# Projecting attention values with stationary weights, and turning them by DMA

### What is the reference?

```python
q = (q_input @ Wq.T + bq).reshape(B, T, 16, 128).transpose(0, 2, 1, 3)
k = q_input @ Wk.T + bk                      # B x T x 128
v = q_input @ Wv.T + bv                      # B x T x 128
mask = pos[None, :] < pos[:, None]
scores = jnp.einsum('bhtd,bsd->bhts', q, k) / sqrt(128)
attn = softmax(where(mask, scores, -1e30)) * row_valid
out = jnp.einsum('bhts,bsd->bhtd', attn, v)
x = layernorm(x + out @ Wo.T + bo)
hidden = fwht(silu(x @ W1.T) * (x @ W3.T))   # 8192 wide
x = layernorm(x + hidden @ W2.T)
```

### What does the change do?

The values are projected as the keys are: the weights are stationary and 512 positions stream by, so that the result lies with the head dimension on the partitions. VectorE adds the bias, now one number a partition, and writes bf16 to a buffer `vT`; a transposing DMA from SyncE's queue, one for each block, brings it to the values' place with the positions on the partitions. The buffers of blocks 0 to 4 are five of the ten probability buffers, so the third exponential waits for their five DMAs; blocks 5 and 7 share another buffer. The rows of the values are 144 elements apart instead of 136.

```diff
-        VW = 136
+        VW = 144
...
+        vT = [pbuf[2 + i] for i in range(5)] + [vb(O_SAFE + 2048 + i * 1024, 512) for i in (0, 1, 0)]
...
             t = 1 + 10 * (blk - 6) + 5 * v
-            return t + (4 * i // 64 if v else 4 * i // 16)
+            return t + 4 * i // 16
...
-            def v_mm(blk, i):
-
-                kt, c = i // 16, i % 16
-                m = mm(pb[v_bank(blk)][:, kt * 128:kt * 128 + 128],
-                       xtb[blk % 3][:, c * 512 + kt * 128:c * 512 + kt * 128 + 128],
-                       wvB[:, c * 128:c * 128 + 128], c == 0, c == DC - 1)
-                if i == 63:
+            def v_mm(blk, c):
+                m = mm(pb[v_bank(blk)][:], wvB[:, c * 128:c * 128 + 128],
+                       xtb[blk % 3][:, c * 512:c * 512 + 512], c == 0, c == DC - 1)
+                if c == DC - 1:
                     m.then_inc(tV, 1)
...
-                for i in range(64):
-                    v_mm(blk, i)
+                for c in range(DC):
+                    v_mm(blk, c)
...
-                if it == 0 and g == 0:
-                    e.wait_ge(vV, k + 1)
+                if it == 0 and g == 0 and k in (0, 5):
+
+                    if k == 0:
+                        e.wait_ge(dVT[0], 16 * 5)
+                    else:
+                        for blk in (5, 6, 7):
+                            e.wait_ge(dVT[blk - 4], 16)
...
             def v_out(blk):
                 e.wait_ge(tV, blk + 1)
-                e.tensor_add(vP3[:, 4 * blk:4 * blk + 4, 0:128], heads(pb[v_bank(blk)]),
-                             BVB[:].unsqueeze(1).to_broadcast([128, 4, 128])).then_inc(vV, 1)
+                if blk == 7:
+
+                    e.wait_ge(dVT[1], 16)
+                e.tensor_scalar_add(vT[blk], pb[v_bank(blk)][:], BV[:]).then_inc(vV, 1)
...
                         e.wait_ge(tQK, nn + 1)
+                        if nn == 2:
+
+                            e.wait_ge(dVT[0], 16 * 5)
...
+            def turn_values(blk):
+                e.wait_ge(vV, blk + 1)
+                e.dma_start_transpose(vP3[:, 4 * blk:4 * blk + 4, 0:128], vT[blk]
+                                      ).then_inc(dVT[max(0, blk - 4)], 16)
+
             for blk in range(8):
                 if blk >= 3:
                     e.wait_ge(tV, blk - 2)
                 src = XBT.rearrange("(c p) s -> p c s", p=128)[:, :, blk * 512:blk * 512 + 512]
                 e.dma_start(xtb[blk % 3].rearrange("p (c s) -> p c s", c=16), src
                             ).then_inc(dXTB[blk % 3], 16)
+                if blk >= 3:
+                    turn_values(blk - 3)
+            for blk in (5, 6, 7):
+                turn_values(blk)
```

More of the change, by code:

```diff
@@ L44, in build_program @@
     BKC = nc.dram_tensor("BKC", [128, 1], F32, kind="ExternalInput")
-    BVR = nc.dram_tensor("BVR", [128, 128], F32, kind="ExternalInput")
+    BVC = nc.dram_tensor("BVC", [128, 1], F32, kind="ExternalInput")
     BOR = nc.dram_tensor("BOR", [128, D], F32, kind="ExternalInput")
@@ L57, in sem @@
             return ent(nc.semaphore(name))
-        GA = ent(nc.sbuf_tensor("GA", [128, 209920], U8))
+        GA = ent(nc.sbuf_tensor("GA", [128, 210432], U8))
         CB = ent(nc.sbuf_tensor("CB", [128, 256], BF16))
@@ L62, in build_program @@
         BK = ent(nc.sbuf_tensor("BK", [128, 1], F32))
-        BVB = ent(nc.sbuf_tensor("BVB", [128, 128], F32))
+        BV = ent(nc.sbuf_tensor("BV", [128, 1], F32))
         RS = ent(nc.sbuf_tensor("RS", [128, 136], F32))
@@ L82, in build_program @@
         dWV = sem("dWV")
+        dVT = [sem("dVT%d" % i) for i in range(4)]
         dXW = [sem("dXW%d" % i) for i in range(16)]
@@ L178, in build_program @@
         O_VP = 172032
[L179 to L184, removed]
+        O_MASK = 181248
+        O_PB = 181760
+        O_AN = 192000
+        O_SAFE = 194048
+        O_BO = 198144
+        O_XTM = 206336
         O_XTB = 0
@@ L541, in beside @@
                             k_mm(blk, c)
-                    for i in range(64):
+                    for i in range(16):
                         if kv_at(blk, 1, i, safe) == nn:
@@ L773, in beside @@
                 for blk in (6, 7):
-                    if kv_at(blk, 1, 63, safe) == nn:
+                    if kv_at(blk, 1, 15, safe) == nn:
                         v_out(blk)
@@ L1144, in gpsimd_program @@
             e.dma_start(BK[:], BKC[:]).then_inc(dBK, 16)
-            e.dma_start(BVB[:], BVR[:]).then_inc(dBV, 16)
+            e.dma_start(BV[:], BVC[:]).then_inc(dBV, 16)
             e.dma_start(maskP, MASKI[:]).then_inc(dMask, 16)
@@ L1356, in _host_inputs @@
     BKCa = C(bk.reshape(128, 1))
-    BVRa = C(np.broadcast_to(bv, (128, 128)))
+    BVCa = C(bv.reshape(128, 1))
     BORa = C(np.broadcast_to(bo, (128, D)))
@@ L1390, in _host_inputs @@
             "W1S": W1S, "W3S": W3S, "W2S": W2S,
-            "BQC": BQCa, "BKC": BKCa, "BVR": BVRa, "BOR": BORa,
+            "BQC": BQCa, "BKC": BKCa, "BVC": BVCa, "BOR": BORa,
             "CONSTI": CONST, "MASKI": maskP,
```

### Where does the old version spend its time?

One profiled execution on the slowest core, in us unless ns is written; L12 is line 12 of the kernel. 1 busy time (PEld: TensorE's weight loads), 2 busy tenths in 40 slices (PEclk: granted clock), 3 DMA queues, 4 the chain that ended last, 5 costly groups with the idle time before them and its releaser, 6 DMA issues.

```text
span 1894.1 us, 31802 instructions; the slowest of 8 cores (1891.5 to 1894.1 us)
## 1 busy us (share of the span) xinstructions
PE 1877.6 (99%) x10727; PEld 943.0 (50%) x10727; DVE 722.5 (38%) x1148; ACT 490.4 (26%) x909; POOL 117.4 (6%) x207
## 2 busy tenths in 40 slices
PE   9999999999999999999999999999999999999998
PEld 4556666666644444444444444444444444444444
DVE  1112322221232250523516767763378983021112
ACT  1114889999711111111111111111110000010001
POOL 1003561110000000000000000000000000000000
PEclk9999999999999999999999999999999999999999
DMA  9766420101156222222222222224447655587554
GB/s 284 213 174 223 124 57 16 29 14 30 38 150 211 79 67 75 81 67 72 84 67 69 86 69 68 83 84 145 148 164 211 190 154 147 157 270 208 161 151 134
DMA packets 116254, 229.88 MB, mean 121 GB/s; under 512 B 37696, under 2 KB 54096, under 8 KB 112384
## 3 DMA queue, kind: packets, MB, share of 16 engines
q1 hardware_dynamic: 108848, 184.06, 33.6%
q0 software_dynamic: 5520, 32.68, 5.4%
q10 hardware_dynamic: 1728, 11.01, 1.8%
HBM read 203.60 MB, written 16.78 MB: 116 GB/s over the span
## 4 chain that ended last, share of the span: by engine, by line
PE 98%; ACT 1%; DVE 1%; issue 0%; DMA 0%; POOL 0%; SPq 0%; DVEq 0%; ACTq 0%; POOLq 0%
PE PS L402 98%; DMA GA<-XW 0%; ACT GA L1078 0%; POOL GA L1176 0%; ACT GA L1036 0%; DVE GA L758 0%; DVE GA L899 0%; DVE GA L903 0%; DVE GA L900 0%; ACT GA L1117 0%; SPq L1203 0%; DVE GA L902 0%; DVE GA L715 0%; DVE GA L915 0%; DVE GA L916 0%
## 5 line engine op out<-in xcount | busy, mean ns | idle before, releaser
L402 PE MATMUL PS<-GA 128*128 128x512 bf16 (+2 forms) x10566 | 1870.0, 338 | 7.7 <-DVE GA L704 1.6
L402 PEld LDWEIGHTS PS<-GA 128*128 128x128 bf16 x10566 | 928.8, 99 | 926.6 <-issue 23.0
L1078 ACT ACTIVATE GA<-PS 128x512 bf16<-128x512 f32 (+1 forms) x576 | 302.5, 563 | 45.1 <-PE PS L402 29.5
L1101 ACT ACTIVATE GA<-PS 128x512 f32<-128x512 f32 x128 | 76.5, 597 | 765.8 <-PE PS L402 765.8
L946 DVE TENSOR_TENSOR GA<-GA,PS 128x512 bf16<-128x512 f32 x128 | 88.0, 688 | 453.6 <-PE PS L402 453.6
L955 DVE TENSOR_TENSOR GA<-PS,GA 128x512 f32<-128x512 f32 (+1 forms) x33 | 21.9, 665 | 232.6 <-PE PS L402 232.6
L1109 ACT ACT_TABLE_LOAD x2 | 2.6, 1283 | 407.0 <-DVE LNS L984 407.0
L758 DVE TENSOR_TENSOR GA<-PS,GA 128x512 f32<-128x512 f32 x32 | 22.1, 690 | 154.7 <-PE PS L402 154.4
L1094 ACT ACTIVATE GA<-PS 128x512 bf16<-128x512 f32 x128 | 75.7, 591 | 10.5 <-PE PS L402 10.5
L1176 POOL TENSOR_TENSOR GA<-GA 128x128 bf16<-128x128 bf16 x128 | 52.6, 425 | 252.0 <-ACT GA L1078 250.2
L710 DVE TENSOR_SCALAR GA<-PS,BQ 128x512 bf16<-128x512 f32 x16 | 21.1, 1356 | 98.7 <-PE PS L402 98.7
(11 more groups left out here) (57 smaller groups left out, 365.3 us busy)
## 6 DMA issues: line engine op xcount, KB each, us to landing
GA<-W2S SPq DMA_DIRECT2D x256, 256.0 KB, 2.9
GA<-W1S SPq DMA_DIRECT2D x76, 512.0 KB, 4.1
GA<-W3S SPq DMA_DIRECT2D x76, 512.0 KB, 4.1
GA<-XBT SPq DMA_DIRECT2D x8, 2048.0 KB, 13.2
GA<-WOS ACTq DMA_DIRECT2D x4, 2048.0 KB, 24.4
GA<-XOWN POOLq DMA_DIRECT2D x8, 1024.0 KB, 7.0
X1D<-GA POOLq DMA_DIRECT2D x8, 1024.0 KB, 6.0
GA<-X1D POOLq DMA_DIRECT2D x8, 1024.0 KB, 15.0
```

Source lines behind the costliest of these rows:

```text
L402: return e.matmul(out, lhsT, rhs, start=start, stop=stop, skip_group_check=True)
L1078: e.activation(p_tile(nn)[:, c0:512], pb[score_bank(nn)][:, c0:512], AF.Exp, scale=SC).then_inc(sE, 1)
L1101: e.activation(silu[n % 2], pb[g_bank(n)][:], AF.Silu).then_inc(sSil, 1)
```

### What were the times without the change?

| | |
|---|---|
| time, median of 3 runs | 1895.04 us (1894.36 to 2285.15) |
| time of the profiled execution | 1895.61 us |
| its span on the slowest core | 1894.1 us |
| TensorE (PE) busy | 1877.6 us (99%), 10727 matmuls |
| VectorE (DVE) busy | 722.5 us (38%) |
| ScalarE (ACT) busy | 490.4 us (26%) |
| GpSimd (POOL) busy | 117.4 us (6%) |
| mean granted TensorE clock of the cores | 0.998 to 0.999 of full speed |

### Did it help?

Slower: a run takes 1.6% more time than it did.

The changed kernel takes 1925.83 us (median of 4 runs, 1925.59 to 1926.52) against 1895.01 us before: ratio 1.0164, 95% interval [1.0152, 1.0176]. It is 31 us slower, far outside the forecast range. Runs in which a whole die ran slow in either kernel are left out of every comparison and count here.

A forecast was written before the change was run, and what follows sets the result against it. The prediction took TensorE to bound the kernel; 2.5 us saved on value matmuls and 0 us added by the new DMAs gave 1895.0 - 2.5 = 1892.5 us, range 1889.0 to 1897.0 us.

The forecast's parts named there:

- TensorE bounds the kernel: Whole kernel: TensorE is 98% of the chain that ended last, so time off its stream comes off the end nearly one for one.
- the new DMAs put 0 us on the path: Eight transposing DMAs of the values: blocks 0 to 4 turned early, 5 to 7 wanted only at the sixth query group; 0 us.
- like DMAs: Earlier transposing DMAs of the kernel: 1.18 us of the queue each, landing after 2.5 us, at worst 7.4 us.
- The case against the forecast: Block 7's eviction waits for block 5's DMA, slowed by output weights: 3 us, perhaps 6, so 1895.5 to 1898.5 us.
- The gain: Value projection: 64 narrow matmuls become 16 wide ones, 3.83 to 3.52 us a block, saving 0.31 us, 2.5 us over eight.
- the eviction keeps its size: VectorE's eviction of the values was claimed to keep its size in the changed kernel.
- blocks 0 to 4 are turned in time: Values of blocks 0 to 4 were claimed to be turned long before the third exponential tile, which now waits for them.

### Why was the prediction wrong?

The kernel got 31 us slower (1925.8 against 1895.0 us) because VectorE's eviction of block 7's values waits for the transposing DMA of block 5, whose buffer it reuses. That DMA is issued at 160.15 us into the load of the output weights, lands 28.8 us later, and holds up the work behind it on VectorE, so that TensorE stands idle for 4.2 to 6.6 us. With a buffer of its own for block 7 the changed kernel took 1894.0 us. That is the main cause, and the single wait carries the whole loss: 8.4 us in every run, and 23.2 us more in most runs through a lowered clock afterwards.

- **That TensorE bounds the kernel: right.** The time for which it was kept waiting came out at the end: the wait itself cost 6.8 us.
- **That the new DMAs put 0 us on the path: wrong, and the step that failed.** It rested on like DMAs that land in 2.5 us, at worst 7.4 us; those run in the quieter stretches of attention. Of the eight new ones only the last, in such a stretch, landed in 2.4 us; the first five took 10.6 to 10.9 us, each beside a key load, and nothing waited for them. Block 5's met 8 MB of output weights and 2 MB of residual input, and its 544 small packets came through between packets of about 15 KB, in 28.8 us. With three of the four weight loads issued 15 to 20 us later it landed in 10.6 us, the wait was met in time, and the kernel took 1893.9 us.
- **The case against the forecast was named, but priced too low.** The prediction's other side was this very wait. It had the DMA landing at about 184 us and a price of 3 to 6 us, 1895.5 to 1898.5 us. The DMA landed at 188.9 us. The certain part of the price is 1902.4 - 1894.0 = 8.4 us, from the two runs of the changed kernel whose clock recovered for good; at 1902.4 us these too lie outside the range. Of this 6.8 us is the wait itself: with dummy matmuls in the idle time, which keep the clock at 1.00, the kernel took 1900.8 us. The other 1.6 us is put down to the clock's way down and back (granted 0.62 and then 0.50, or 1.2 GHz, on one core from 185 to 195 us); it is a difference between runs on two chips and not tested by itself.
- **What no part of the forecast had: the clock long after the wait.** In seven of nine runs of the changed kernel at least one pair of cores ended some 23 us late with a mean clock of 0.98; where it was profiled, the pair came back to full clock after the idle time, fell to 0.81 some 5 us later and stayed there until about 360 us. That adds 1925.6 - 1902.4 = 23.2 us. It hangs on the wait: none of 10 runs without the wait had it, none of 9 in which the DMA landed in time, none of 37 of the kernel before, but 2 of 10 of the kernel before with just such a DMA and wait added. That TensorE's idle time is what counts in the wait rests on six runs with that time filled by dummies, none of which had it. So it is a second price of the same wait, paid in some runs only, and it makes up three quarters of the measured loss.
- **The gain: right in mechanism, mis-sized.** The saving was put at 0.31 us a block and 2.5 us in all. It measures 7.02 - 6.91 = 0.11 us a block, an estimated 0.9 us over eight; the kernel without the wait is 1.0 us faster than before (0.9995, an interval that includes 1). The paces had been taken as busy time over count of a group of rows, 59.9 and 220.3 ns; from one eviction to the next they are 55.7 and 216 ns. Both were about 4 ns too high, and 64 such errors do not cancel against 16.
- **What else was said of the new work:** that the eviction keeps its size was right (0.69 us before, 0.75 us after), and so was that blocks 0 to 4 are turned in time; nothing in the trace waits for their DMAs.

The Trainium skill, "TensorE: Matmul & The Clock Gate", section "Part 1: The HAM clock gate", knows a clock of 13/16 of full speed as a limit on peak current that takes a whole die. The trace agrees with the level (0.81) but not with the reach: in the profiled execution cores 6 and 7 had it while 4 and 5 of the same die ran at 1.00.

### What carries over to other kernels?

Before a DMA is called hidden, look at what else is in flight when it is issued: its time to landing in a quiet stretch says nothing of a stretch in which large loads fill the DMA engines, and a transfer of many small packets can suffer badly there (28.8 us against 2.4 us). Find what its completion frees, here a shared buffer of 1 KB a partition, and who stands behind the one that waits for it; a buffer of its own, or large loads issued a little later, took the loss away. And an idle time of some 6 us on a busy TensorE cost far more than itself here (8.4 us in every run, 23 us more in most), so price a possible new wait with the clock that may follow it, and take a pace from the distance of two events, not from busy time over a count.

### What did the runs show of the hardware that was not expected?

- After an idle time of 4 to 7 us the granted clock could go back to 1.00, fall to 0.81 some 5 us later, and stay there for about 160 us (199 to 360 us), on two neighbouring cores together, with TensorE busy throughout, and then return to 1.00 without any further idle time. It hit one pair in most such runs, two or three pairs in others. Other cores with the same idle time were back at 1.00 within some 15 us and stayed there. Why one pair and not another was not found. The length of the idle time does not decide it: in one execution core 7 was hit after 4.2 us and core 5 was not after 6.6 us. One hint stands in the four profiled executions with the idle time: the two cores of each of the three hit pairs came back to full clock within 1.0 us of each other, while of the 13 other pairs 11 were 1.7 us or more apart and two were as close. No run tests it.
- The kernel before has the level 0.81 as well, on cores 0 to 3, for 4 to 7 us at a time between 230 and 254 us, where it costs next to nothing. TensorE was not idle ahead of it, so the level itself does not need an idle time. The stretch of 160 us on a pair was not seen without one in the runs counted here.
- Three DMA queues with work got 183, 188 and 179 packets in 13 us while they moved 2.74, 1.41 and 0.05 MB.
